# A graph network kernel: a deeper ring of buffers in layer one, and scatters paced by TensorE

## The edit

In layer one, four buffers each for `hot_t`, `hot_d` and `msg`, the new ones laid in words of other tiles that are free then; five half-blocks of PSUM are used in turn instead of four; TensorE gathers into one half as soon as that half is free; VectorE makes `hot_t` four blocks ahead and `hot_d` two. The fp8 copies that ScalarE stores still have two buffers. The scatters are no longer awaited eight at a time: each waits only for the one eight before it. And ahead of each eight (a run, 416 in all) GpSimd waits until TensorE has got far enough: 138 runs are dealt out over the sort, 154 over layer one, and the last 124 over layer two at the rate of 154 for the whole layer.

```diff
@@ -38,6 +38,7 @@
 WHOLE = (P - 1) // 16 * 16
 RING = 4
 FOUND = 5
+HALF = SBG // 2
 LEAD = 3
 
 
@@ -64,6 +65,7 @@
         self.b = place % self.per_chunk
         self.slot = place % 2
         self.third = self.number % 3
+        self.fourth = place % RING
         self.h0 = self.n * self.b
         self.n = min(self.n, HB - self.h0)
         self.hs = slice(self.h0, self.h0 + self.n)
@@ -203,6 +205,20 @@
         near_now = msg_more[:, 0, :].bitcast(BF16)[:, 0:SBG * P].rearrange("p (s m) -> p s m", s=2)
         near1 = lo_bc[:, 0:HB * P // 2]
         more = lo_bc[:, HB * P // 2:HB * P]
+        spare_words = rec_in[:, :, :, :].rearrange("p b g q -> p (b g q)").bitcast(BF16)
+        hot_d_flat = hot_d[:, :, :, :, :].rearrange("p r a n t -> p (r a n t)")
+        hot_t_flat = hot_t[:, :, :].rearrange("p s m -> p (s m)")
+        msg_flat = msg[:, :, :, :].rearrange("p s g q -> p (s g q)")
+        msg_more_flat = msg_more[:, :, :].rearrange("p s q -> p (s q)").bitcast(BF16)
+        wide_d, wide_t, wide_m = SBG * WIN, SBG * P, SBG * 3 * D
+        piece = lambda flat, first, n: flat[:, first:first + n]
+        windows_of = lambda flat: flat.rearrange("p (a n t) -> p a n t", n=WIN, t=2)
+        hot_d0 = [windows_of(piece(flat, k * wide_d, wide_d)) for flat in (hot_d_flat, spare_words) for k in (0, 1)]
+        hot_t0 = [piece(hot_t_flat, 0, wide_t), piece(hot_t_flat, wide_t, wide_t),
+                  piece(msg_more_flat, wide_t, wide_t), piece(msg_more_flat, 2 * wide_t, wide_t)]
+        msg0 = [flat.rearrange("p (g q) -> p g q", g=SBG) for flat in (
+            piece(msg_flat, 0, wide_m), piece(msg_flat, wide_m, wide_m), piece(hot_t_flat, 2 * wide_t, wide_m),
+            piece(msg_more_flat, 3 * wide_t, wide_m))]
         in_groups = lambda words: words.rearrange("p (g q) -> p g q", g=BG)
         halved = lambda words: words.bitcast(BF16).rearrange("p (g q t) -> p g q t", g=BG, t=2)[:, :, :, 1]
         msg_words = [msg[:, :, :, :].rearrange("p s g q -> p (s g q)").bitcast(F32),
@@ -697,9 +713,18 @@
             pool.affine_select(out=earlier[:, :, :], in_=earlier[:, :, :], compare_op=ALU.is_gt, fill=0.0,
                                base=0, pattern=[[1, G], [0, P]], channel_multiplier=-1).then_inc(numbered, 1)
 
-            def wait_run(c, g):
-                for lane in range(LANES):
-                    pool.wait_ge(scattered[lane], landed(lane, c.number, len(range(lane, g, LANES))))
+            runs = NCH * -(-G // LANES)
+            sort_runs = runs // 3
+            sum_runs = (runs - sort_runs) * 5 // 9
+
+            def wait_for_tensor(run):
+
+                if run < sort_runs:
+                    pool.wait_ge(moved_done, 1 + NCH * run // sort_runs)
+                elif run < sort_runs + sum_runs:
+                    pool.wait_ge(gathered[0], RING + SBLOCKS * (run - sort_runs) // sum_runs)
+                else:
+                    pool.wait_ge(gathered[1], 2 + BLOCKS * (run - sort_runs - sum_runs) // sum_runs)
 
             def scatter_chunk(c, loads):
                 pool.wait_ge(ranked, c.number + 1)
@@ -713,14 +738,15 @@
                 pool.wait_ge(staged, 2 * c.number + 2)
                 for g in range(G):
                     lane = g % LANES
-                    if g and lane == 0:
-                        wait_run(c, g)
-                    if g in (16, 32, 48):
+                    if lane == 0:
+                        wait_for_tensor(c.number * -(-G // LANES) + g // LANES)
+                    if g >= LANES or c.number:
+                        pool.wait_ge(scattered[lane], landed(lane, c.number, len(range(lane, g, LANES))))
+                    if g - (LANES - 1) in (16, 32, 48):
                         pool.sem_inc(spent, 1)
                     pool.indirect_dma_start(
                         out=slot_dram[c.number], out_offset=bass.IndirectOffsetOnAxis(ap=idx_now[:, c.slot, g:g + 1], axis=0),
                         in_=recs[:, c.slot, g, :], in_offset=None).then_inc(scattered[lane], 16)
-                wait_run(c, G)
 
             for number in range(NCH):
                 scatter_chunk(Chunk(number // 2, number % 2), 4 if number == NCH - 1 else len(SPANS) + 1)
@@ -1009,7 +1035,7 @@
                 dve.wait_ge(gathered[q], blk.number + 1)
                 dve.wait_ge(near_kept, blk.number + 1)
                 by_two = lambda tile: tile.rearrange("p (a t) -> p a t", t=2)
-                v.tensor_tensor(by_two(hot_t[:, blk.slot, 0:blk.n * P]), by_two(lo_bc[:, blk.across]),
+                v.tensor_tensor(by_two(hot_t0[blk.fourth][:, 0:blk.n * P]), by_two(lo_bc[:, blk.across]),
                                 far_p.to_broadcast([P, blk.n * P // 2, 2]), ALU.is_equal).then_inc(hot_t_made[q], 1)
 
             def make_hot_td(blk):
@@ -1041,15 +1067,18 @@
                 v.tensor_copy(banks[:, 5, WIN:WIN + 1], part_two[:, :].bitcast(F32))
                 dve.drain()
                 first = SourceBlock(0, 0)
-                make_hot_t(0, first)
-                make_hot_t(0, first.ahead(1))
+                for k in range(RING):
+                    make_hot_t(0, first.ahead(k))
+                for k in (0, 1):
+                    make_hot_d(0, first.ahead(k), hot_d0[k])
                 for blk, more in source_sweep(dve):
+                    if more >= RING:
+                        make_hot_t(0, blk.ahead(RING))
                     if more >= 2:
-                        make_hot_t(0, blk.ahead(2))
-                    make_hot_d(0, blk, hot_d[:, blk.slot])
-                    if blk.b == 1:
+                        make_hot_d(0, blk.ahead(2), hot_d0[blk.ahead(2).fourth])
+                    if blk.b == 3:
                         add_sums(0, agg, blk.chunk, 1 - blk.par, blk.number + 1)
-                add_sums(0, agg, NCH, 1, SBLOCKS + 2)
+                add_sums(0, agg, NCH, 1, SBLOCKS + 4)
                 dve.drain().then_inc(added[0], 1)
 
             def sum_edges():
@@ -1289,7 +1318,8 @@
                 act.sem_inc(w_out[slot], 16)
                 act.sem_inc(far_out[slot], 16)
                 act.sem_inc(near_out[slot], 16)
-            act.sem_inc(near_kept, 2)
+            act.sem_inc(near_kept, RING)
+            act.sem_inc(taken[0], 1)
             act.sem_inc(far_kept, 4)
 
             def copy_prefixes(c):
@@ -1373,9 +1403,9 @@
 
                     act.wait_ge(hot_t_made[0], blk.number + 1)
                     wait_alone(act, near_out[blk.slot], 16 * (SBPC * blk.turn + blk.place // 2) + 16)
-                    s.copy(near_now[:, blk.slot, 0:blk.n * P // 2].bitcast(F8), hot_t[:, blk.slot, 0:blk.n * P],
+                    s.copy(near_now[:, blk.slot, 0:blk.n * P // 2].bitcast(F8), hot_t0[blk.fourth][:, 0:blk.n * P],
                            saturate=False).then_inc(near_kept, 1)
-                    act.wait_ge(near_kept, blk.number + 3)
+                    act.wait_ge(near_kept, blk.number + RING + 1)
                     act.dma_start(near_dram[bass.ds(blk.chunk, 1), :, halves(blk)].rearrange("c p s -> (c p) s"),
                                   near_now[:, blk.slot, 0:blk.n * P // 2]).then_inc(near_out[blk.slot], 16)
 
@@ -1384,11 +1414,12 @@
                     load_lo(first.ahead(k))
                 keep_near(first)
                 for blk, more in source_sweep(act):
-                    act.wait_ge(gathered[0], blk.number + 3)
+                    act.wait_ge(gathered[0], blk.number + RING + 1)
                     act.wait_ge(summed[0], blk.number + 1)
-                    for j, n in ((0, 5), (1, blk.n - 5)):
-                        s.copy(msg[:, blk.slot, 5 * j:5 * j + n, :].rearrange("p g f -> p (g f)"),
-                               banks[:, 2 * blk.slot + j, 0:3 * D * n]).then_inc(taken[0], 1)
+                    for j, n in ((0, HALF), (1, blk.n - HALF)):
+                        s.copy(msg0[blk.fourth][:, HALF * j:HALF * j + n, :],
+                               banks[:, (2 * blk.place + j) % FOUND, 0:3 * D * n].rearrange("p (g f) -> p g f", g=n)
+                               ).then_inc(taken[0], 1)
                     if more >= 1:
                         keep_near(blk.ahead(1))
                     if more >= SBPC:
@@ -1480,7 +1511,8 @@
         def _(pe):
             t = nc.tensor
             pe.sem_inc(moved_done, 1)
-            for q in range(4):
+            pe.sem_inc(gathered[0], RING)
+            for q in (1, 2, 3):
                 pe.sem_inc(gathered[q], 2)
             pe.wait_ge(numbered, 9)
             pe.wait_ge(lows_made, 1)
@@ -1591,7 +1623,7 @@
             def start_sums(q):
 
                 t.matmul(banks[0:3 * D, 7, 0:WIN], null[0:1, 0:3 * D], null[0:1, 0:WIN], start=True, stop=True
-                         ).then_inc(summed[q], 2)
+                         ).then_inc(summed[q], RING if q == 0 else 2)
 
             def slots_of(blk, g):
                 return slice(g * P, (g + 1) * P)
@@ -1609,22 +1641,25 @@
                 mm.then_inc(summed[q], 1)
 
```

(21 more changed lines are left out.)

## The computation

```python
x = _layernorm(x + segment_sum(x[src], dst))                                # layer one
h = (1 + eps) * x + segment_sum(relu(x[src] + edge_attr), dst)              # layer two
x = _layernorm(x + relu(relu(h @ W1.T + b1) @ W2.T + b2))
x = _layernorm(x + segment_sum(x[src] * edge_weight[:, None], dst) @ W)     # layer three
norm = deg_inv_sqrt[src] * deg_inv_sqrt[dst]
gate = sigmoid(x[src] @ w_src + x[dst] @ w_tgt + gate_bias)
x = _layernorm(x + segment_sum((norm * gate)[:, None] * x[src], dst))       # layer four
```

## The kernel as it stood

| | |
|---|---|
| time, median of 3 runs | 9035.69 us (8993.51 to 9054.74) |
| profiled execution | 9049.61 us, span 9047.8 us |
| busy: PE, PEld, DVE, ACT, POOL | 69%, 62%, 71%, 35%, 47% of the span |
| scatters (L720) | x3224, 3218.8 us busy, 70.2 to 5402.6 us |
| of them before 1800 us, 1800 to 4000 us, after 4000 us | 985, 1346, 893 |
| the sort | to about 1815 us |
| layer one, its sums | about 1815 to 3940 us |
| layer two, its sums | about 4045 to 6200 us |
| layers three and four | the rest |

### Its profile

One profiled execution on the slowest core, in us unless ns is written; L12 is line 12 of the kernel. 1 busy time (PEld: TensorE's weight loads), 2 busy tenths in 40 slices (PEclk: granted clock), 3 DMA queues, 4 the chain that ended last, 5 costly groups with the idle time before them and its releaser, 6 DMA issues.

```text
span 9047.8 us, 263401 instructions
## 1 busy us (share of the span) xinstructions
PE 6203.2 (69%) x110667; PEld 5587.3 (62%) x110667; DVE 6388.3 (71%) x7053; ACT 3164.9 (35%) x4113; POOL 4242.7 (47%) x4075
## 2 busy tenths in 40 slices
PE   5665555555555555555555567776888885999998
PEld 5555555444444444444444446666888885999998
DVE  7776566755555555554444458885999998999996
ACT  2232222245555555520110111111999995000000
POOL 4555666666565556566666650000444443222221
PEclk8777777777878777766666669997999998999998
DMA  7675111155555555533333333332888885666663
GB/s 134 118 135 93 24 23 23 23 144 138 142 142 139 137 135 140 138 76 79 84 83 82 78 84 116 117 118 87 277 280 278 282 279 174 200 198 197 199 199 104
DMA packets 1224727, 1243.72 MB, mean 137 GB/s; under 512 B 661236, under 2 KB 1017396, under 8 KB 1223734
## 3 DMA queue, kind: packets, MB, share of 16 engines
q1 hardware_dynamic: 846161, 753.26, 30.2%
q10 hardware_dynamic: 274786, 427.06, 17.3%
q0 software_dynamic: 103168, 54.68, 2.7%
HBM read 834.10 MB, written 400.43 MB: 136 GB/s over the span
## 4 chain that ended last, share of the span: by engine, by line
DVE 20%; PE 20%; issue 17%; ACT 16%; another core or an unknown queue 12%; DMA 7%; ACTq 5%; DVEq 2%; SPq 0%; POOL 0%; POOLq 0%
ACT msg_more L1376 6%; PE banks L1607 5%; DMA lo_bc<-source_marks 4%; ACT agg L1438 4%; ACT msg L1390 3%; DVE hot_d L1002 3%; PE banks L1517 3%; DMA target_marks<-agg 3%; DVE msg L1167 2%; PE banks L1511 2%; ACTq L1360 2%; PE banks L1510 2%; ACTq L1379 2%; DVE msg L1173 2%
## 5 line engine op out<-in xcount | busy, mean ns | idle before, releaser
L720 POOL DMA_INDIRECT slot_table<-recs,idx_now x3224 | 3218.8, 998 | 1986.3 <-issue 1089.9
L732 POOL TENSOR_TENSOR msg<-msg 128x448 f32<-128x448 f32 x728 | 965.3, 1326 | 2575.6 <-DVE msg L1105 1556.3
L1607 PE MATMUL banks<-hot_d,msg 128*96 128x256 bf16 x11466 | 1768.9, 308 | 78.9 <-issue 57.7
L1607 PEld LDWEIGHTS banks<-hot_d,msg 128*96 128x96 bf16 x11466 | 1454.3, 140 | 156.5 <-issue 100.3
L1002 DVE TENSOR_TENSOR hot_d<-lodl,banks 128x2560 bf16<-128x2560 bf16 (+2 forms) x702 | 1123.6, 1601 | 363.7 <-remote 343.2
L1438 ACT CAST agg<-agg 128x3584 fp8e4<-128x3584 bf16 x364 | 1147.8, 3179 | 149.9 <-DMA target_marks<-agg 106.5
L1636 PE MATMUL banks<-parts,lo_bc 128*128 128x32 bf16 x15288 | 540.6, 181 | 700.3 <-issue 408.3
L1615 PE MATMUL banks<-parts,hot_t 128*128 128x96 bf16 x5096 | 401.3, 242 | 873.1 <-ACT msg L1390 674.2
L1636 PEld LDWEIGHTS banks<-parts,lo_bc 128*128 128x128 fp8e4 x15288 | 477.6, 99 | 821.3 <-issue 662.8
L1615 PEld LDWEIGHTS banks<-parts,hot_t 128*128 128x128 bf16 x5096 | 311.4, 117 | 1041.1 <-issue 975.4
L1390 ACT CAST msg<-banks 128x480 bf16<-128x480 f32 (+1 forms) x1040 | 522.2, 554 | 998.1 <-remote 561.3
(11 more groups left out here) (201 smaller groups left out, 9640.8 us busy)
## 6 DMA issues: line engine op xcount, KB each, us to landing
dl_bc<-row_table SPq DMA_DIRECT2D x364, 448.0 KB, 5.2
target_marks<-agg SPq DMA_DIRECT2D x364, 448.0 KB, 3.5
dl_bc<-target_marks SPq DMA_DIRECT2D x364, 448.0 KB, 4.3
lo_bc<-row_table ACTq DMA_DIRECT2D x468, 320.0 KB
slot_table<-zeros SPq DMA_DIRECT2D x52, 1617.0 KB, 10.6
rec_in<-slot_table ACTq DMA_DIRECT2D x364, 231.0 KB
lo_bc<-source_marks ACTq DMA_DIRECT2D x364, 224.0 KB
near<-source_marks SPq DMA_DIRECT2D x364, 224.0 KB
```

The costliest lines, as they stand in the source:

```text
L720: pool.indirect_dma_start(out=slot_dram[c.number], out_offset=bass.IndirectOffsetOnAxis(ap=idx_now[:, c.slot, g:g + 1], axis=0), in_=recs[ ...
L732: pool.tensor_tensor(msg3[:, n % ring, :, at + D:at + 2 * D], msg3[:, n % ring, :, at:at + D], top3[:, n % ring, :, at:at + D], ALU.subtra ...
L1607: mm = t.matmul(banks[0:3 * D, 6 + blk.par, 0:WIN], rows[:, g, :], hot[:, g // 2, :, g % 2], start=(blk.b == 0 and g == 0), stop=(blk.b == ...
```

## A guess before measuring

It took ScalarE to set layer one's floor, with scatters slowing TensorE in the sort and layer two. 9036 - 260 (layer one) + 80 (sort) + 20 (layer two) = 8876 us; predicted 8875 us, range 8690 to 9030 us.

## On the chip

New time over old: 1.0193, so slower.

The changed kernel takes 9193.55 us (median of 10 runs, 9187.00 to 9208.35), the kernel before 9018.79 us beside it: a ratio of 1.0193, 95% interval 1.0176 to 1.0211. Its profiled execution has a span of 9197.3 us against 9047.8 us, 149.5 us more.

What follows compares the result with a forecast made beforehand.

Steps and rivals of the forecast that it cites:

- The pacing: Over sort and layers: takes no scatter away, only moves them; 80 us lost in the sort, 20 us in layer two.
- a fixed price per scatter: Sort: each scatter beside TensorE costs about 0.7 us, so 119 more scatters lose 80 us.
- the count: Sort: 1104 scatters instead of 985, 119 more.
- a window that never drains: Sort and layer two, within the rival: each scatter gets dearer, some 150 us lost.
- strongest way to the other side: Layer one's stalls are TensorE's own, deeper rings absorb nothing, scatters get dearer: about 9170 us; slower by over 1%: 0.10.
- its floor: Layer one: ScalarE sets it, 3.32 us a block, 1726 us for 520 blocks.
- Two thirds of the stalls above it: Layer one: of 390 us of stalls, four buffers and earlier gathers save 260 us.
- Layer two: 888 scatters instead of some 860 beside its sums, 20 us lost; thinner spreading doesn't help at a fixed price.

## Review

### Why the prediction was wrong

**What made the kernel slower.** The change let GpSimd issue its scatters without the stop of some 2 us that it used to make after each eight, and the sort took 419 us longer. The longer a row of scatters runs, the less TensorE gets done beside it. In the kernel before (905 to 1809 us of its trace) TensorE began 10.4, 8.5, 5.6 and 3.4 matmuls a microsecond in the four stretches of 2.5 us from the start of a row of eight; 3.1 in the first and 5.5 in the second microsecond of the stop; and 10.4 again at the start of the next row. The changed kernel's rows in the sort are mostly of 16, 22 or 24. With the stop put back and everything else of the change kept, the kernel took 8768 us, 0.9775 of the kernel before, where the changed one takes 1.0193 of it; the sort fell from 2239 to 1728 us. On one chip, small copies of 2.1 us between the runs of eight, with nothing awaited, took the sort from 2240 to 1851 us, with nearly as many scatters in it (1068, 1078 without the copies). So it is a stop in issuing that counts, and not the wait for the landing. A stop of 0.58 us did nothing (2265 us). Without waits for TensorE, a stop at each sixteenth scatter did next to nothing (4821 us, against 5125 us with no stop and 1772 us with one at each eighth).

**The pacing was not the harm; it was the rescue.** Without GpSimd's waits for TensorE, but with the stops gone, the kernel took 11306 us: the sort crept at the pace of the scatters. The pauses of these waits are nearly all the stops that the changed kernel has. In the sort they come too rarely: 138 runs are released by 52 events, so two or three runs go out as one row. In layers one and two the runs are released one by one; in layer two GpSimd stood 104 times for TensorE, 564 us in all. Released in the sort after the prefixes instead of after the move, the rows of the same length cost 180 us less (sort 2059 us), since they no longer begin right ahead of the prefix matmuls, a chain of TensorE and ScalarE that feels every stall. That is a second, smaller cause. No run shows what this point of release costs when the stops are in: then GpSimd, slowed by them, hardly ever waits for it (12 us with the stop put back, 36 us with the copies, 484 us in the changed kernel).

**The step that failed: a fixed price per scatter.** The prediction read 0.67 us per scatter from stretches of the kernel before and charged the sort for 119 more, 80 us. The sort lost 419 us, with 83 more, some 5 us each. All these stretches had a stop after every eighth scatter; the price was one of scatters with stops. The warning was in the change's own words: each scatter waits only for the one eight before it. At some 1.27 us per scatter that one landed long ago, and such a wait hardly ever stops anything: 19 us in the changed kernel's sort, where the old one took 351 us. A smaller slip is in the count: each run was taken as eight scatters, but a chunk's 62 columns make seven runs of eight and one of six, so 1078 fell into the sort and not 1104. The prediction did name a window that never drains as part of its strongest way to the other side, at 9170 us, but gave slower outcomes a tenth of the chances. That 9170 us is near the measured 9194 us is luck: it had 150 us lost in the sort and layer two and nothing saved in layer one, where 419 us were lost in the sort alone and the two layers saved 272 us.

**Layer one: right in kind.** The prediction took its floor as 1726 us, 3.32 us a block, and nearly without scatters beside it the layer took 1724 us. That it is ScalarE which sets this floor was not tested by a run. Two thirds of the stalls above it were expected to go, 260 us. The changed kernel saved 203 us; the rings alone, with the old stops and no waits for TensorE, 255 us against the kernel before on another chip, with 154 fewer scatters beside the layer. Why the rings work there is seen in ScalarE's idle before its copies of the gathered rows: 998 us before, 561 us of it ended by a releaser that isn't named (remote). The profile of the changed kernel splits these copies by buffer, 2239 to 4158 us (busy, mean ns, idle before by releaser):

```profile
L1420 ACT CAST msg<-banks 128x480 bf16<-128x480 f32 (+1 forms) x520 | 261.1, 554 | 391.1 <-issue 185.1 <-remote 156.5 <-PE banks L1639 25.9
...
L1420 ACT CAST hot_t<-banks 128x480 bf16<-128x480 f32 x260 | 132.6, 562 | 197.6 <-issue 87.3 <-remote 86.5 <-PE banks L1639 15.7
L1420 ACT CAST msg_more<-banks 128x480 bf16<-128x480 f32 x260 | 128.4, 546 | 200.6 <-remote 92.2 <-issue 85.4 <-PE banks L1650 11.3
```

Together that is 789 us of idle, 335 us of it remote: 209 us less, and all of it from the remote part. It is about what the layer saved.

**Layer two: the wrong sign.** Expected were 20 us lost, measured were 69 us saved. Without scatters the layer takes 1497 us. The rest over the number of scatters is 656 / 876 = 0.75 us before and 587 / 952 = 0.62 us after; with the copies as stops it is (2212 - 1497) / 952 = 0.75 us again, and with the old stop and the waits for TensorE (2225 - 1497) / 1100 = 0.66 us. These come from several chips. The price depends on how scatters are grouped, in either direction; why stops made of copies cost in layer two what they save more than twice over in the sort was not settled.

**The clock did not make the loss.** In the sort the changed kernel was granted 0.68 of the full clock from 452 to 678 us where it had 0.78 before. In one chunk of it the clock was 1.00 (2.4 GHz) from 1343 to 1348 us, where TensorE was busy without a break, and 0.50 (1.2 GHz) from 1358 to 1373 us, where it stood still between short pieces; when it took up work again it had 0.62 at first. The prefix matmuls got slower, 266 ns in the mean instead of 242 for one half of them, 136 us of busy time in both halves. But the move's matmuls, now free of scatters, took 93 us less, and over the whole sort TensorE was busy for 1022 us, where it had been for 1083 us. All of the 419 us, and 61 more, is idle time.

**Where TensorE's idle time lies.** The profile puts much of TensorE's idle down to "issue", nothing that it names. In the kernel without stops or waits for TensorE, the longest such idle, 88.4 us, lies in a handover: ScalarE's copy of TensorE's counts begins 88.2 us after the last matmul that makes them, and TensorE goes on 0.4 us after that copy. With no scatter beside it the same copy begins 0.3 us after its matmul. Over the 52 chunks these handovers take 79 us in the kernel before, 273 us in the changed one and 69 us with the copies as stops. The matmuls that wait for no one are slowed too: from 2160 to 2185 us of that run, single matmuls begin 0.7 to 2.8 us apart.

**What is not shown.** Whether the matmul itself ends late or its signal arrives late can't be told, since the ends of matmuls are modelled in the profile. The Trainium skill, page "Advanced Engine Details and Errata", section "Engine Queue Depths", gives 64 entries for TensorE's queue. The 32 matmuls and 32 weight loads that follow such a wait are no sign of it, as they are what the kernel's four buffers of eight matmuls let through; no run shows a queue that ran dry. The same skill, page "DMA: Bandwidth & Descriptors", section "Queues, rings and completion order", says that each DMA engine takes turns between the queues it has work for, packet by packet. By that rule a row of scatters wouldn't lock anyone out for 88 us, with the DMA engines at most a quarter busy; where the lock sits can't be read from these traces.

Nor did any run space the scatters evenly: with a 2 us stop per eight a scatter comes some 1.5 us after the last in the mean, with the stop at each sixteenth 1.38 us, with one copy 1.31 us. Whether the mean pace counts beside the stop is left open; the fall along each row speaks for the stop.

### What to carry to other kernels

A barrier (here GpSimd's wait for all eight scatters) can do a second job that nobody wrote down. Before a wait is relaxed on an engine that issues many indirect DMAs, look in the trace at what the other engines get done in its idle gaps; here 2 us of silence per eight scatters were worth some 400 us. When an engine waits for "issue", look which handover of the kernel it stands at, and when the other side of it got its signal. A cost per operation read off a trace holds for the pattern in which these operations came, so when the change alters the pattern, the price is the first thing to doubt. And when work is dealt out by another engine's progress, count the releases: fewer releases than runs mean that several runs go out as one.

### What was unexpected of the hardware

- TensorE stood up to 88.4 us between two matmuls while GpSimd issued a scatter every 1.27 us; ScalarE, which it waited for, began its copy 88.2 us after the matmul that it needed, against 0.3 us with no scatter beside it; the sort went from 1772 to 5125 us by that alone (both without waits for TensorE, with and without a stop after each eight).
- The kernel is steep in the row's length and in the stop's: a stop at each eighth gives a sort of 1772 us, at each sixteenth 4821 us; a stop of 2.14 us takes 389 us off the changed kernel's sort, one of 0.58 us nothing.
- The same kernel, the one before, takes 8749 us on one chip and 8950 to 9019 us on others, a spread as large as most effects told of here.
